# Quantising x on VectorE as int16 patterns, in place of two Pool operations per sequence

## What was changed

VectorE quantises x of each sequence in one operation with an int16 result, at the head of the iteration before the one that uses it. The int16 patterns, read as bf16, go through TensorE's transposes, and ScalarE reads the bank as int16 and writes bf16. The two Pool operations and the cast of sequence 0 are gone.

```diff
+        bank_xTi = bank[3][:].bitcast(I16)
...
-        xq_b = lora_sb[:, 1, :].bitcast(BF16).rearrange("p (i h) -> p i h", i=2)
+        xq_bits = lora_sb[:, 0, :].bitcast(BF16).rearrange("p (i h) -> p i h", i=2)
...
-            pool.wait_ge(xq_done, 1)
-            for b in range(1, NB):
-                pool.wait_ge(qx_done, 1 + b // 2)
-                if b >= 2:
-                    pool.wait_ge(xq_done, b)
-                pool.tensor_scalar(junk[:], xs[:, b, :], gate[:, b:b + 1], qx[:, b:b + 1],
-                                   ALU.mult, ALU.mult).then_inc(xf_done, 1)
-                pool.wait_ge(xf_done, b)
-                if b >= 2:
-                    pool.wait_ge(xt_ps, b - 1)
-                pool.tensor_scalar(xq_b[:, b % 2, :], junk[:], ROUND, ROUND, ALU.add,
-                                   ALU.subtract).then_inc(xq_done, 1)
...
-                act.activation(xq_t[:, b % 2, :, :], bank_xT[:, 0:H].rearrange("p (k e) -> p k e", k=KH),
+                act.activation(xq_t[:, b % 2, :, :], bank_xTi[:, 0:H].rearrange("p (k e) -> p k e", k=KH),
                                ACT.Copy).then_inc(xt_done, 1)
...
-                    mm = pe.transpose(bank_xT[:, k * P:(k + 1) * P], xq_b[:, b % 2, k * P:(k + 1) * P],
+                    mm = pe.transpose(bank_xT[:, k * P:(k + 1) * P], xq_bits[:, b % 2, k * P:(k + 1) * P],
                                       ident_b[:])
...
             def x_quantise(b):
-                link(dve.tensor_scalar(xq_i[:, b % 2, :], xs[:, b, :], gate[:, b:b + 1], qx[:, b:b + 1],
-                                       ALU.mult, ALU.mult))
-                dve.tensor_copy(xq_b[:, b % 2, :], xq_i[:, b % 2, :]).then_inc(xq_done, 1)
+                if b >= 2:
+                    dve.wait_ge(xt_ps, b - 1)
+                dve.tensor_scalar(xq_i[:, b % 2, :], xs[:, b, :], gate[:, b:b + 1], qx[:, b:b + 1],
+                                  ALU.mult, ALU.mult).then_inc(xq_done, 1)
...
             for b in range(NB + 2):
+                if b + 1 < NB:
+                    x_quantise(b + 1)
                 if b == 2:
                     residual(0)
                 if b < NB:
```

More of the change, by code:

```diff
@@ L54 @@
 EPS = 1e-5
-ROUND = 1.5 * 2 ** 23
 WARM_UP = 3
@@ L279, in build @@
         qx_done = sem("qx_done")
-        xf_done = sem("xf_done")
         band_done = sem("band_done")
```

## The program it belongs to

```python
gate = jax.nn.sigmoid(yc)
x_gated = x * gate[:, :, None]                       # _L0_cond_ref
scale = 127.0 / jnp.clip(jnp.max(jnp.abs(x), axis=-1, keepdims=True), EPS)
xq = jnp.clip(jnp.round(x * scale), -128.0, 127.0) / scale
gate = jax.nn.silu(_bitlinear(x, w_gate))            # xq @ ternary(w).T
up = _bitlinear(x, w_up)
return _bitlinear(gate * up, w_down)
...
x = x + _L0_ffn_ref(_L0_cond_ref(...), ...)
x = x + _L1_ffn_ref(_L1_cond_ref(...), ...)
```

## The kernel as it stood

| | before |
|---|---|
| runs | 168.85 us median of 3 (168.68 to 170.33) |
| profiled execution | 170.38 us, span 168.6 us |
| busy | PE 152.7 us (91%), DVE 116.5 us (69%), ACT 95.7 us (57%), POOL 54.8 us (33%) |
| L431, Pool product, x7 | 6.3 us, mean 894 ns |
| L436, Pool rounding, x7 | 13.7 us, mean 1963 ns |
| 58 to 64 us | PE 5.78, DVE 5.32, ACT 6.00, POOL 4.39 us busy of 6.00 |
| 70 to 76 us | PE 3.77, DVE 5.59, ACT 6.00, POOL 0.00 us busy of 6.00 |
| 80.2 to 92 us | PE 10.29, DVE 11.09, ACT 6.92, POOL 6.16 us busy of 11.80 |
| 92 to 101 us | PE 8.99, DVE 7.48, ACT 5.42, POOL 2.97 us busy of 9.00 |
| granted clock of TensorE, 58 to 131 us | 1.00 |

### Profiler output for the unedited kernel

The page is one execution under the profiler, slowest core; times in us unless marked ns, Lnnn a source line. Parts: engine busy times, 40 slices in busy tenths (PEclk is TensorE's granted clock), DMA queues, the critical chain, the costliest instruction groups (busy, mean ns, idle before and its releaser), DMA issues.

```text
span 168.6 us, 2275 instructions
## 1 busy us (share of the span) xinstructions
PE 152.7 (91%) x761; PEld 94.8 (56%) x761; DVE 116.5 (69%) x267; ACT 95.7 (57%) x154; POOL 54.8 (33%) x54
## 2 busy tenths in 40 slices
PE   4679999996999899659798999999999999999993
PEld 2132488862788464324445464645454867688783
DVE  1555999599989998696999977499967311107362
ACT  3053899114999899998728384949565520420200
POOL 7104999969100569000079413505100000000000
PEclk9955799997599999999999999999999999999999
DMA  2999999500001960000000000000000000000093
GB/s 64 224 376 385 414 419 427 229 0 0 0 2 61 377 230 0 4 0 0 0 2 4 2 0 0 0 4 0 2 0 0 4 0 0 0 0 6 0 368 129
DMA packets 6718, 15.74 MB, mean 93 GB/s; under 512 B 897, under 2 KB 1153, under 8 KB 6706
## 3 DMA queue, kind: packets, MB, share of 16 engines
q1 hardware_dynamic: 6338, 15.31, 24.5%
q10 hardware_dynamic: 368, 0.28, 0.7%
HBM read 13.49 MB, written 2.10 MB: 92 GB/s over the span
## 4 chain that ended last, share of the span: by engine, by line
PE 60%; ACT 13%; DVE 13%; issue 8%; DMA 5%; ACTq 0%; DVEq 0%
PE bank L883 13%; PE bank L806 8%; PE bank L746 8%; PE bank L835 7%; DMA lora_sb<-in_lora 5%; PE bank L665 4%; PE bank L693 4%; PE bank L694 4%; ACT tern_d L491 3%; DVE raw_up L1152 3%; ACT cond L571 3%; PE bank L657 2%; DVE hmax L1155 2%; PE bank L771 2%; DVE cond L1070 1%
## 5 line engine op out<-in xcount | busy, mean ns | idle before, releaser
L806 PE MATMUL bank<-tern_g,l1ab 128*128 128x464 bf16 (+1 forms) x96 | 22.5, 356 | 4.3 <-DVE raw_up L1152 2.3
L806 PE MATMUL bank<-tern_u,l1ab 128*128 128x464 bf16 (+1 forms) x96 | 22.5, 357 | 0.0
L883 PE MATMUL bank<-m_h,fr 128*128 128x512 f32 (+1 forms) x72 | 22.3, 378 | 0.0
L835 PE MATMUL bank<-tern_d,delta 128*128 128x512 bf16 (+1 forms) x88 | 20.3, 379 | 1.0 <-DVE fr L1174 1.0
L1152 DVE TENSOR_TENSOR raw_up<-bank,cond 128x464 f32<-128x464 f32 (+1 forms) x24 | 15.2, 633 | 7.7 <-ACT cond L571 7.3
L578 ACT ACTIVATE raw_up<-raw_up,hq 128x1376 int16<-128x1376 f32 x8 | 11.5, 1440 | 15.6 <-DVE hq L1162 15.6
L431 POOL TENSOR_SCALAR junk<-xs,gate,qx 128x512 f32<-128x512 f32 x7 | 6.3, 894 | 33.9 <-DVE qx L1105 19.4
L571 ACT ACTIVATE cond<-bank,s_g 128x464 f32<-128x464 f32 (+1 forms) x24 | 15.2, 638 | 3.6 <-PE bank L806 3.5
L1155 DVE TENSOR_REDUCE hmax<-raw_up 128x1 f32<-128x464 f32 (+1 forms) x24 | 15.1, 631 | 0.8
L436 POOL TENSOR_SCALAR lora_sb<-junk 128x512 bf16<-128x512 f32 x7 | 13.7, 1963 | 6.0 <-PE bank L728 5.5
L806 PEld LDWEIGHTS bank<-tern_g,l1ab 128*128 128x128 bf16 x96 | 8.6, 98 | 12.6 <-ACT l1ab L539 3.4
(11 more groups left out here) (190 smaller groups left out, 286.5 us busy)
## 6 DMA issues: line engine op xcount, KB each, us to landing
raw_gate_down<-in_w_gate_t SPq DMA_DIRECT2D x4, 688.0 KB, 12.5
raw_up<-in_w_up_t SPq DMA_DIRECT2D x4, 688.0 KB, 16.3
xs<-in_x SPq DMA_DIRECT2D x8, 256.0 KB, 10.2
out_x<-xs SPq DMA_DIRECT2D x7, 256.0 KB, 2.3
raw_gate_down<-in_w_down_t SPq DMA_DIRECT2D x2, 768.0 KB, 5.5
cond<-in_cond_w SPq DMA_DIRECT2D x4, 256.0 KB, 6.7
wbt<-in_w_base_t SPq DMA_DIRECT2D x1, 1024.0 KB, 9.9
raw_gate_down<-in_w_down_t SPq DMA_DIRECT2D x2, 512.0 KB, 7.7
```

The lines of the kernel that those rows point to most:

```text
L806: mm = pe.matmul(dst[:, 0:w], xq_t[:, b % 2, k, :], w_t[:, k, f0:f0 + w], start=(k == 0), stop=(k == KH - 1))
L835: mm = pe.matmul(bank_down[:], h_t[0:rows, b % 2, j, :], tern_d[0:rows, j, :], start=(j == 0), stop=(j == KF - 1))
L883: pe.matmul(bank_y[n_res][:, h0:h1], a[:, b, k, :], m[:, k, h0:h1], start=(n == 0), stop=False)
```

## On the chip

The edit cost 0.69% of the run time.

| | before | after |
|---|---|---|
| median of 20 runs each | 169.34 us (168.43 to 170.59) | 170.77 us (169.88 to 171.83) |
| ratio | | 1.0069 (1.0038 to 1.0099) |
| profiled execution, span | 170.38 us, 168.6 us | 171.6 us, 169.8 us |
| busy PE / DVE / ACT / POOL | 152.7 / 116.5 / 95.7 / 54.8 us | 152.8 / 118.7 / 95.8 / 34.8 us |

The kernel became slower by 0.69%, about 1.2 us.

The account below looks back on a forecast made before the run. Limit in the loop: ScalarE until about 76 us, VectorE in the third sequence, TensorE from about 92 us. +0.1 and +0.55 us gave +0.65 us at most, +0.5 us with early relief: 169.4 us, range 168.2 to 170.5 us.

Parts of the forecast that it names:

- Pool is off the path: Whole loop: Pool's results were ready well before the transposes, so the sum is made on VectorE, iteration by iteration.
- Where VectorE waits for silu, 0.55 us more disappears: Most iterations, ahead of the first chunk's product: VectorE idles 0.74 us (second sequence), 2.17 us (sixth), absorbing the new operation.
- Ahead of the product at 91 us the loss and a relief nearly cancel, +0.1 us: VectorE limits there; the scale operation, disturbed by Pool, should regain 0.46 us against the new operation's 0.55 us.
- the full 0.55 us is passed on: Ahead of the product at 117.45 us: TensorE already waits 0.50 us and limits from 118 us, so +0.55 us.
- The slower way: New operation at 117 us stretched by 1.07 us beside the 0.65 us: 170.6 us; slower by over 1% given 0.13.

## Afterwards

### Why the prediction was wrong

The change took 20 us of work from Pool and gave VectorE one operation per sequence. 169.4 us was forecast, 0.55 us above the 168.85 us known then, in a range up to 170.5 us; measured were 170.77 us, 1.0069 times the kernel before (1.0038 to 1.0099). The direction and the place were right, the size was not. A part of the miss of the range is its base: 20 runs of the kernel before have a median of 169.34 us, and 168.85 x 1.0069 would be 170.0 us. But the increase itself was about 1.2 us in place of 0.5 us, and that is an error of the forecast.

- **Pool is off the path, and what it did is worth nothing by itself: held in the main.** Pool's busy time fell from 54.8 to 34.8 us and the kernel became slower. From the quantisation of sequence 0 to the first product of the sixth sequence (VectorE's product of gate and up, one for each column chunk) it was 52.46 us in place of 52.65 us, a gain of 0.19 us.
- **Where VectorE waits for silu, 0.55 us more disappears: held.** For sequence 6 the idle time ahead of the next product went from 2.17 to 1.72 us, and the product did not come later.
- **Ahead of the product at 91 us the loss and a relief nearly cancel, +0.1 us: sign off by a little.** From the product before it to this one it took 5.75 us in place of 5.86 us, 0.11 us less. The scale operation that ran beside Pool's rounding in 0.62 us took 0.16 us, another small one 0.16 us in place of 0.27 us, and the new operation of 0.55 us occupied the queue for less, as the next started before it ended: 90.55 to 91.01 us, 0.46 us.
- **At 117 us "the full 0.55 us is passed on": this is the step that failed.** The forecast left Pool's two subtractions there out of the sum, as the change does not touch them. The new operation took 1.45 us. It started at 117.37 us while Pool's last subtraction ran (117.27 to 118.53 us) and ended at 118.82 us; TensorE's transposes of sequence 7 waited 1.44 us for it, and the third chunk of the seventh sequence started 1.28 us later than before. With that one Pool subtraction held back until the quantisation was done, the quantisation took 0.55 us, and the stretch from the sixth to the seventh sequence's first product, 9.34 us before and 10.70 us after, was 9.80 us. So of 1.36 us, 0.46 us is the operation itself and 0.90 us is waiting for Pool.
- **The slower way was named, but taken as the unlikely one.** The forecast had a new operation stretched as the small addition ahead of it was (1.23 us where such an addition takes 0.16 us), for 170.6 us; it reckoned 1.07 us for the stretching, and 0.90 us was measured. The trace before gave reason to expect it: Pool's two subtractions ran from 115.79 us for 2.83 us, to 118.62 us, the second from 117.36 us, and the new operation was to start at about 117.4 us, just behind the second's start.

The main cause of the slowdown is therefore the meeting of two engines at one place: VectorE's quantisation of sequence 7 was put where Pool's running subtraction holds it. It cost 1.36 us there, 0.90 us of it waiting, and less the 0.19 us gained earlier in the loop this is the 1.2 us that was measured. With sequence 7 quantised one iteration earlier, where VectorE is idle, and all else as changed, the kernel took 0.9997 times the time before (0.9959 to 1.0035), and the stretch was 9.33 us: the loss is gone. With both of Pool's last subtractions held back, the small addition fell from 1.23 to 0.16 us and the stretch to 8.72 us.

Which operations are held could be read from the traces. The product of a PSUM bank with one SBUF tile and the row maximum of one tile kept 0.63 or 0.64 us while Pool subtracted. The quantisation (one SBUF tensor into another) and the addition of two SBUF tiles were held. The quantisation's duration fits an operation at twice the row maximum's rate: the ternary rounding, a like operation with one scalar per row, took 1.18 us for 1856 elements and 1.02 us for 1536, 0.5 ns per element, against (1.21 - 0.68) / 512 = 1.04 ns for the row maximum. The held quantisation ended 0.29 us after Pool's subtraction, less than its own 0.55 us; 512 elements at 0.5 ns are an estimated 0.26 us, so the rest of it seems to pass while it waits. One trace shows this, and no run varied it.

The Trainium skill, "SBUF — State Buffer", section "Who interferes with whom", states that VectorE has one port pair of its own and shares a second one with GpSimd under an exclusive lock. A VectorE operation in a two-port mode, which a `tensor_scalar` can enter, contends for it, as does one with two SBUF inputs while GpSimd reads SBUF, and whichever engine issues first makes the other wait for its whole instruction; one with a single SBUF input outside those modes does not contend. By that rule the quantisation at 117 us, if its rate is that of a two-port mode, had to wait behind Pool's subtraction, and a product beside the same subtraction not. The trace agrees: 1.45 us for the quantisation, and 0.64 us, as elsewhere, for the product that ran beside it in the kernel before, at 117.45 us.

### What to carry to other kernels

Before an operation is moved to an engine, look at what the other engines are doing at the very time when it will run, here Pool beside VectorE, and not at their busy share: a tiny operation with an absurd duration (four numbers in 1.23 us) marks such a place, and whatever is put right behind it may be held in the same way. When one of several equal insertions loses, move only that one: here an idle stretch of VectorE, one iteration earlier, took it for nothing.

### What the runs showed of the hardware

Pool seems to be held in turn. Its first subtraction of the last pair took 1.60 us in the changed kernel, having started at 115.70 us during a VectorE operation on two SBUF tensors (115.43 to 116.18 us); the second took 1.26 us. With both started after that stretch the pair took 2.50 us. No run moved that VectorE operation alone.

TensorE's granted clock falls and rises at different times ahead of the loop. Views by stretch of the changed kernel and of the one with sequence 7 earlier, 10 to 20 us (length; busy and count of PE, PEld, DVE, ACT, POOL; granted clock; DMA share; GB/s):

```profile
10.00:20.00 10.00, 10.00 (x13) 3.61 (x12) 6.70 (x10) 5.23 (x16) 5.36 (x5) 0.51 1.05 386
```

```profile
10.00:20.00 10.00, 10.00 (x19) 4.08 (x18) 7.97 (x11) 6.46 (x17) 6.52 (x6) 0.66 1.06 389
```

A clock of 0.51 is the lower level (1.2 GHz) almost throughout, 0.66 a mixture with the upper one (2.4 GHz): it was 0.50 from 10 to 19 us in the first, and from 11 to 17 us in the second. TensorE had begun both times with warm-up products at 2.30 us and then waited, 2.35 us in the first and 1.71 us in the second, for the scaled weights. The eight products that followed took 7.02 and 5.78 us, and the first product of the codebook started at 20.33 and 18.61 us. This 1.7 us is larger than the effect studied here. Single times contain it; distances inside the loop do not.
